# A graph network kernel: the one-hot product in seven parts instead of five, and the update's operations placed later within their step

## The chip, the cores and the metric

One core of one Trainium2 chip. The metric is the device time of one launch in microseconds (us), median of several runs of the same program.

## What is computed

The reference is one message-passing layer with a residual and a layer norm. There are 3125 nodes with 128 features and 103,125 edges sorted by destination.

```
radial = _gaussian_smearing(distances)                 # 50 values per edge
edge_features = concat([x[row], x[col], radial])       # row = src, col = dst
h = silu(edge_features @ Wm1 + bm1)
h = silu(h @ Wm2 + bm2)
messages = h @ Wm3 + bm3
out = segment_sum(messages, col)                       # per destination node
u = silu(concat([x, out]) @ Wu1 + bu1)
u = silu((u @ Wu2 + bu2) @ Wi1 + bi1) @ Wi2 + bi2
return layernorm(x + u)
```

## The kernel before

**Tiles.** The edges are cut into 202 half groups of 512 edges, h = 0 to 201; two make a group of 1024. `P` is x times the first block of Wm1 for all nodes (`p_out` in SBUF, `p_rows` in HBM). The first layer of a half group is the row of `P` of each edge's source node plus a product of `left` and `feat` for the rest.

**Source rows come in two ways.** For seven of every eight half groups GpSimd (POOL in the profile) fetches them: `gather` (line 543) issues four indirect DMAs of 128 rows each into one of eight slots of `rows`, and TensorE transposes the four tiles into PSUM (L698) before the product with `left` (L703). For the half group with k = 1 (`HOT_HALF`) only one of its four tiles is gathered. The other three, 384 edges, are made by multiplication: VectorE compares the edge's source node (`src_b`, broadcast by a DMA of ScalarE's queue) with the 25 blocks of 128 node numbers (`hot_src`, L1264, 25 comparisons of 128x384 per turn), and TensorE multiplies `p_high` and `p_low`, two fp32r halves of `P`, by those one-hot blocks into bank 7 (`sum_hot`, L715, 50 matmuls per turn).

**Turns and steps.** The work of a half group is a step; k = h mod 8 is its place in a turn of eight. Every engine has its own instruction stream with the same steps, and semaphores between them. The first eight steps are written out, then a loop of 19 turns, then a loop of 5 "early" turns (h = 160 to 199), then the last steps. Here is the order inside a step on the engines that matter:
- PE: `first_layer(h)` (transposes L698, product L703); `second_layer(h - 1)` (L725); `window_product` (L770, even k); `sum_over_dst(h - 2)` (L739, and the count L745 for odd k); a part of `sum_hot` (L715) at the end of steps k = 4, 5, 6, 7 and 0. The part made at step k is that which VectorE compared in step k - 1.
- DVE: `h1` (L1284), `take_index(h + 8)` (L1187, which lets POOL gather into the slot just freed), `hot_edges` (L1192, even k), `h2` of h - 1 (L1297), `add_window` (L1221, even k), `count_hot` (L1199) and `take_sums` (L1211, L1213) for odd k, then `hot_src` (L1264) in steps k = 3 to 7.
- ACT: tanh of the first layer (L962), squares (L915), tanh of the second layer (L972), exponentials (L921), the bias fill (L978). In step k = 1 its queue issues the DMA that loads `src_b` for the turn (L985).

**The update in the early turns.** While the last 40 half groups run, the node update of the finished nodes is done beside them, one chunk of 512 nodes per turn: `first_tanh` (ACT, k = 0), `first_silu` (DVE L1227, k = 1), `update_b` (PE L781, k = 2), `second_tanh` (ACT L936 and L937, k = 3), `second_silu` (DVE L1233, k = 4), `update_c` (PE L791, k = 5), `add_x` (DVE L1240, k = 5), `squares_of_y` (ACT L944, k = 6), `sum_squares` (DVE L1246, k = 7). On PE `update_c` stands right behind the first layer of its step; on DVE the update's operations stand behind `hot_src`.

**Split of P.** In the written-out first turn ACT copies `p_high` (L992) and DVE makes `p_low` (L1272), one part of five blocks per step.

**The end.** POOL's last gather is that of h = 200. After the edges the last nodes are updated (lines L781, L791 with `p_out` and `q_out`), and the results are stored.

Of the kernel before, what the change touches and what calls it, by code (L numbers as in the profile page):

```python
# [40 lines left out]
ALU = mybir.AluOpType  # L41
# [12 lines left out]
GT = GROUP // TILE  # L54
SLOTS = 8
HOT_HALF = 1
HOT_PARTS = 5
HOT_TILES = 3
FAR = 8191

# [1 line left out]
def gnn_kernel(nc, x, src, dst, dist, Wm1, bm1, Wm2, bm2, Wm3, bm3, Wu1, bu1, Wu2, bu2, Wi1, bi1,  # L62
# [4 lines left out]
    NB = -(-N // P)  # L67
# [20 lines left out]
    with ExitStack() as ctx:  # L88
# [11 lines left out]
        bank = [ctx.enter_context(nc.psum_tensor(f"bank{n}", [P, HALF], F32)) for n in range(8)]  # L100
# [77 lines left out]
        hot_count = sb("hot_count", [P, 2, WIN])  # L178
        node_i = sb("node_i", [P, NB], I32)
        node = sb("node", [P, NB])  # L180
        PART = NB // HOT_PARTS
        HOT_COLS = HOT_TILES * TILE
        src_b = sb("src_b", [P, HOT_COLS])
        src_hot = sb("src_hot", [P, 2, PART, HOT_COLS], F32R)
# [158 lines left out]
        def loops(h):  # L343

            return not isinstance(h, int)
# [228 lines left out]
        def _(pe):  # L574
# [131 lines left out]
            def sum_hot(r, part):  # L706

                if not loops(r) and part == 0:
                    pe.wait_ge(folded, 1)
                if not loops(r):  # L710
                    pe.wait_ge(low_done, part + 1)
                pe.wait_ge(src_hot_ready, r * HOT_PARTS + part + 1)
                for b in range(PART):
                    for table in (p_high, p_low):
                        mm = nc.tensor.matmul(bank[7][:, 0:HOT_COLS], table[:, part * PART + b, :],  # L715
                                              src_hot[:, part % 2, b, :], start=part == 0 and b == 0 and table is p_high,
                                              stop=True, skip_group_check=True)
                mm.then_inc(hot_summed, 1)

            def second_tiles(k, tiles, filled=False):  # L720
# [62 lines left out]
            def update_c(run, n):  # L783

                at, up = Place(run, n), run[1]
                pe.wait_ge(up["s2_done"], n + 1)
                if not loops(n) and n >= 2:
                    pe.wait_ge(up["y_done"], n - 1)
                for j in range(at.count):
                    m = min(P, at.size - j * P)  # L790
                    mm = nc.tensor.matmul(at.c_bank[0:m, j * D:(j + 1) * D], at.s2[:, j * P:j * P + m],  # L791
                                          wi2c[:, :], start=True, stop=True)
                mm.then_inc(up["c_ps"], 1)

            def step(h, g, g2, g4, k, n=None):

                if loops(h) or h < H:
                    first_layer(h, g2, g4, k)
                if n is not None and k == 5:
                    update_c(early_run, n)  # L800
                if loops(h) or 1 <= h <= H:
                    second_layer(h - 1, (k - 1) % SLOTS)
                if k % 2 == 0 and later(h, 4):
                    window_product(g - 2, (k // 2) % 2)
                if loops(h) or 2 <= h <= H + 1:
                    sum_over_dst(h - 2, g - 1, (k - 2) % SLOTS)
                if n is not None and k == 2:
                    update_b(early_run, n)
                if k >= SLOTS - HOT_PARTS + 1 and (loops(h) or h < SLOTS):
                    sum_hot(g4, k - (SLOTS - HOT_PARTS + 1))  # L810
                if k == 0 and (loops(h) or h == H - 2):
                    sum_hot(g4 - 1, HOT_PARTS - 1)

# [62 lines left out]
        def _(act):  # L876
# [77 lines left out]
            def step(h, r, g2_next, k, n=None):  # L954


                if loops(h) or h < H:
                    size = half_edges(h)
                    act.wait_ge(pre_done, h + 1)
                    if later(h, 2):  # L960
                        act.wait_ge(h1_ready, h - 1)
                    nc.scalar.activation(th1[:, k % 2, 0:size], pre_bank(h, k)[:, 0:size], ACT.Tanh, scale=0.5)\  # L962
                        .then_inc(tanh1_done, 1)
                if loops(h) or h + 2 < H:

                    squares(h + 2, g2_next, (k + 2) % SLOTS)
                if loops(h) or 1 <= h <= H:
                    size = half_edges(h - 1)
                    act.wait_ge(l2_done, h)
                    if later(h, 3):  # L970
                        act.wait_ge(h2_ready, h - 2)
                    nc.scalar.activation(th2[:, (k - 1) % 2, 0:size], l2_ps[(k - 1) % 2][:, 0:size], ACT.Tanh, scale=0.5)\  # L972
                        .then_inc(tanh2_done, 1)
                if loops(h) or h + 2 < H:
                    gaussians(h + 2, (k + 2) % SLOTS)
                if later(h, 2) and (loops(h) or h < H):
                    act.wait_ge(h2_ready, h - 1)
                    nc.scalar.activation(l2_ps[k % 2][:, :].rearrange("p (t d) -> p t d", d=D),  # L978
                                         b2_all[:, :].rearrange("p (a d) -> p a d", a=1).broadcast_to([P, HT, D]),
                                         ACT.Copy).then_inc(b2_filled, 1)  # L980
                if k == HOT_HALF and (loops(h) or h < SLOTS):

                    if loops(h):
                        act.wait_ge(src_hot_ready, r * HOT_PARTS)
                    act.dma_start(src_b[:, :], src_rows[bass.ds(r * 4 + 4, 1), HALF * (HOT_HALF % 2):  # L985
                                                        HALF * (HOT_HALF % 2) + HOT_COLS].broadcast_to([P, HOT_COLS]))\
                        .then_inc(src_b_loaded, 16)
                if not loops(h) and h < HOT_PARTS:
                    bs = slice(h * PART, h * PART + PART)
                    if h == 0:  # L990
                        act.wait_ge(p_done, NCH)
                    nc.scalar.activation(p_high[:, bs, :], p_out[:, bs, :], ACT.Copy).then_inc(high_done, 1)  # L992
                if n is not None and k == 0:
                    act.wait_ge(z_added, h - 4)
                    first_tanh(early_run, n)
                if n is not None and k == 3:
                    second_tanh(early_run, n)
                if n is not None and k == 6:
                    squares_of_y(early_run, n)
# [16 lines left out]
            act.wait_ge(base_done, 1)  # L1016
            with act.If(is_fast(act) > 0):
                for h in range(8):
                    if h == HOT_HALF:
                        act.wait_ge(src_stored, 16)  # L1020
                    step(h, 0, (h + 2) // 4, h)
                with act.Fori(0, LOOPS - EARLY) as i:
                    for k in range(SLOTS):
                        step(i * 8 + (8 + k), i + 1, i * 2 + (2 + (k + 2) // 4), k)
                with act.Fori(0, EARLY) as n:
                    for k in range(SLOTS):
                        h = FIRST_EARLY + k
                        step(n * 8 + h, n + h // 8, n * 2 + (h + 2) // 4, k, n)
                for h in range(H - 2, H + 1):
                    step(h, h // 8, (h + 2) // 4, h % 8)  # L1030
                deviation(early_run)
# [39 lines left out]
        def _(dve):  # L1071
# [183 lines left out]
            def hot_src(h, r, part):  # L1255


                dve.wait_ge(src_b_loaded, r * 16 + 16)
                if part == 0 and loops(r):
                    dve.wait_ge(hot_summed, r * HOT_PARTS)  # L1260
                if part >= 2:
                    dve.wait_ge(hot_summed, r * HOT_PARTS + part - 1)
                for b in range(PART):
                    m = nc.vector.tensor_scalar(src_hot[:, part % 2, b, :], src_b[:, :],  # L1264
                                                node[:, part * PART + b:part * PART + b + 1], None, ALU.is_equal)
                m.then_inc(src_hot_ready, 1)

            def split_p(part):

                dve.wait_ge(high_done, part + 1)  # L1270
                bs = slice(part * PART, part * PART + PART)
                nc.vector.tensor_tensor(p_low[:, bs, :], p_out[:, bs, :], p_high[:, bs, :], ALU.subtract).then_inc(low_done, 1)  # L1272

            def step(h, r, g, k, n=None):
# [35 lines left out]
                    take_sums(g - 1, 1 - s, b)  # L1310
                if not loops(h) and 1 <= h <= HOT_PARTS:
                    split_p(h - 1)
                if k >= SLOTS - HOT_PARTS and (loops(h) or h < SLOTS):
                    hot_src(h, r, k - (SLOTS - HOT_PARTS))
                if n is not None and k == 1:
                    first_silu(early_run, n)
                if n is not None and k == 4:
# [2 lines left out]
                    add_x(early_run, n)  # L1320
                if n is not None and k == 7:
                    sum_squares(early_run, n)

            take_turned()
            center_wi2()
# [133 lines left out]
```

## Time and profile before

| | |
|---|---|
| median of 3 runs | 979.36 us (979.02 to 980.78) |
| the profiled execution | 981.39 us |
| its span, first to last instruction | 979.5 us |
| PE busy | 926.9 us (95%) |
| DVE busy | 762.4 us (78%) |
| ACT busy | 604.0 us (62%) |
| POOL busy | 715.2 us (73%) |
| mean granted TensorE clock | 0.979 |

Busy time is that in which an engine works on an instruction; the rest is idle before the next one, with the cause of most of it named. "Issue" means that the engine waited for nothing that the profile shows. A wait of one engine costs time only where nothing later makes up for it, so the stretches of the execution are read one by one.

### The profile page before, as it was taken

The numbers are of one execution on the slowest core, as the hardware profiler recorded it, in microseconds if no ns is written. First come the engines' busy times: TensorE is split into PE (matmuls) and PEld (weight loads), VectorE is DVE, ScalarE is ACT, GpSimd is POOL, SyncE is SP. The second block draws the span as 40 slices with busy tenths as digits, with TensorE's granted clock in tenths as the row PEclk, the third lists the DMA queues.
The fourth block names the chain that finished last, engine by engine and source line by source line (L and its number), as shares of the span: only waits on it lengthen the run. The fifth ranks groups of instructions, "written<-read, shape, count | busy, mean of one in ns | idle before, by whom it ended". The sixth has DMA issues, their size and how long they took to land.

```text
span 979.5 us, 22842 instructions
## 1 busy us (share of the span) xinstructions
PE 926.9 (95%) x6158; PEld 795.4 (81%) x6158; DVE 762.4 (78%) x1863; ACT 604.0 (62%) x1080; POOL 715.2 (73%) x748
## 2 busy tenths in 40 slices
PE   5899999999999999999989999899989999999994
PEld 5578888888888888888878888788878787887883
DVE  5797887787797788878777778678777778778784
ACT  2576566666666656665655655566655666756744
POOL 6777777777777777777777777777777777777722
PEclk8999999999999999999999999999999999999995
DMA  9844344344444434444443444444443433434402
GB/s 213 231 120 111 106 120 122 102 118 117 119 111 120 120 95 120 123 114 107 119 116 94 122 119 112 103 111 111 117 116 93 121 104 107 123 93 119 120 23 67
DMA packets 67153, 112.60 MB, mean 115 GB/s; under 512 B 19657, under 2 KB 43482, under 8 KB 67134
## 3 DMA queue, kind: packets, MB, share of 16 engines
q1 hardware_dynamic: 37934, 59.02, 21.4%
q0 software_dynamic: 23424, 48.02, 19.7%
q10 hardware_dynamic: 5776, 5.34, 2.5%
q8 instruction: 9, 0.15, 0.1%
q14 instruction: 10, 0.08, 0.0%
HBM read 106.51 MB, written 5.79 MB: 115 GB/s over the span
## 4 chain that ended last, share of the span: by engine, by line
PE 48%; POOL 26%; issue 12%; DVE 6%; DMA 3%; ACT 2%; DVEq 1%; POOLq 0%; SPq 0%; ACTq 0%
POOL rows L543 26%; PE bank L715 13%; PE bank L703 9%; PE bank L725 8%; PE bank L739 8%; PE bank L698 4%; DVE src_hot L1264 3%; DMA rows<-p_rows,index 2%; DMA xn<-in_x_dram 1%; PE bank L770 1%; DVEq L1205 1%; ACT th L972 1%; ACT feat L915 1%; PE bank L791 1%; PE bank L781 1%
## 5 line engine op out<-in xcount | busy, mean ns | idle before, releaser
L543 POOL DMA_INDIRECT rows<-p_rows,index x716 | 692.6, 967 | 220.4 <-issue 205.7
L962 ACT ACTIVATE th<-bank 128x512 f32<-128x512 f32 x202 | 120.5, 596 | 326.5 <-PE bank L703 326.4
L725 PEld LDWEIGHTS bank<-w2half,h 128*128 128x128 f32 x1612 | 209.4, 193 | 102.7 <-issue 101.3
L1284 DVE SCALAR_TENSOR_TENSOR h<-th,bank 128x512 f32<-128x512 f32 x202 | 138.1, 684 | 145.5 <-ACT th L962 142.6
L715 PE MATMUL bank<-src_hot,p_high 128*128 128x384 f32 x625 | 221.3, 354 | 6.8 <-DVE src_hot L1264 6.7
L1264 DVE TENSOR_SCALAR src_hot<-src_b,node 128x384 fp32r<-128x384 f32 x625 | 224.8, 424 | 0.0
L725 PE MATMUL bank<-w2half,h 128*128 128x128 f32 x1612 | 217.2, 278 | 0.4 <-ACT bank L978 0.4
L715 PE MATMUL bank<-src_hot,p_low 128*128 128x384 f32 x625 | 210.9, 337 | 0.0
L739 PE MATMUL bank<-hot,h 128*128 128x64 f32 x1612 | 209.4, 273 | 0.5 <-DVE z L1221 0.5
L703 PE MATMUL bank<-feat,left 128*128 128x512 f32 x404 | 209.2, 600 | 0.0
L739 PEld LDWEIGHTS bank<-hot,h 128*128 128x128 f32 x1612 | 198.0, 193 | 0.7 <-issue 0.7
L1297 DVE SCALAR_TENSOR_TENSOR h<-th,bank 128x512 f32<-128x512 f32 x202 | 137.4, 680 | 40.0 <-ACT th L972 38.9
L921 ACT ACTIVATE feat<-feat,rate 128x512 f32<-128x512 f32 x202 | 145.7, 721 | 0.1
L915 ACT ACTIVATE feat<-near,offset 128x512 f32<-128x512 f32 x202 | 144.1, 713 | 0.0
L972 ACT ACTIVATE th<-bank 128x512 f32<-128x512 f32 x202 | 118.6, 587 | 11.9 <-PE bank L725 11.9
L698 PE MATMUL bank<-ident,rows 128*128 128x128 f32 x716 | 112.8, 276 | 13.7 <-DMA rows<-p_rows,index 13.4
L715 PEld LDWEIGHTS bank<-src_hot,p_high 128*128 128x128 f32 x625 | 117.7, 188 | 9.6 <-DVE src_hot L1264 7.5
L978 ACT ACTIVATE bank<-b_all 128x512 f32<-128x512 f32 x200 | 119.8, 599 | 0.0
L715 PEld LDWEIGHTS bank<-src_hot,p_low 128*128 128x128 f32 x625 | 117.8, 188 | 0.0
L1199 DVE TENSOR_REDUCE hot_count<-hot 128x64 f32<-128x512 f32 x101 | 106.2, 1052 | 0.0
L698 PEld LDWEIGHTS bank<-ident,rows 128*128 128x128 f32 x716 | 85.1, 142 | 22.4 <-issue 18.8
L1192 DVE TENSOR_TENSOR hot<-bank,rel_col 128x512 f32<-128x512 f32 x101 | 68.9, 682 | 0.0
(155 smaller groups left out, 496.6 us busy)
## 6 DMA issues: line engine op xcount, KB each, us to landing
near<-rel_rows SPq DMA_DIRECT2D x101, 256.0 KB
near<-in_edge_weight_dram SPq DMA_DIRECT2D x100, 200.0 KB
rows<-p_rows,index POOLq DMA_INDIRECT x716
src_b<-src_rows ACTq DMA_DIRECT2D x25, 192.0 KB, 3.7
left<-q_rows SPq DMA_DIRECT2D x101, 32.0 KB
p_rows<-p_out SPq DMA_DIRECT2D x6, 256.0 KB, 3.5
q_rows<-q_out SPq DMA_DIRECT2D x6, 256.0 KB
out_dram<-p_out SPq DMA_DIRECT2D x5, 256.0 KB, 2.6
```

The source lines that it names most:

```text
L543: nc.gpsimd.indirect_dma_start(rows[:, s, j, :], None, table, bass.IndirectOffsetOnAxis(ap=index[:, s, j:j + 1], axis=0)).then_inc(gathere ...
L698: nc.tensor.matmul(ps[:, j * TILE:(j + 1) * TILE], rows[:, k, j, :], ident[:, :], is_transpose=True, start=j == 0 and not hot_tile(h, k), ...
L703: nc.tensor.matmul(ps[:, 0:n], left[:, s, :], feat[:, s, at:at + n], start=False, stop=True, skip_group_check=True).then_inc(pre_done, 1)
L715: mm = nc.tensor.matmul(bank[7][:, 0:HOT_COLS], table[:, part * PART + b, :], src_hot[:, part % 2, b, :], start=part == 0 and b == 0 and t ...
L725: mm = nc.tensor.matmul(l2_ps[k][:, j * D:(j + 1) * D], h1[:, k, j * TILE:(j + 1) * TILE], w2half[:, :], start=False, stop=True, skip_grou ...
L739: return nc.tensor.matmul(agg_ps[:, 0:WIN], h2_tile, hot[:, s, t, :], start=t == 0, stop=True, skip_group_check=True)
L915: nc.scalar.activation(feat[:, s, at:at + HALF], near[:, s, at:at + HALF], ACT.Square, bias=offset[:, :]).then_inc(square_done, 1)
L921: nc.scalar.activation(feat[:, s, at:at + HALF], feat[:, s, at:at + HALF], ACT.Exp, scale=rate[:, :])\
L972: nc.scalar.activation(th2[:, (k - 1) % 2, 0:size], l2_ps[(k - 1) % 2][:, 0:size], ACT.Tanh, scale=0.5)\
L1264: m = nc.vector.tensor_scalar(src_hot[:, part % 2, b, :], src_b[:, :], node[:, part * PART + b:part * PART + b + 1], None, ALU.is_equal)
L1284: nc.vector.scalar_tensor_tensor(out=h1[:, k % 2, 0:size], in0=th1[:, k % 2, 0:size], scalar=1.0, in1=pre_bank(h, k)[:, 0:size], op0=ALU.a ...
L1297: nc.vector.scalar_tensor_tensor(out=h2[:, (k - 1) % 2, 0:size], in0=th2[:, (k - 1) % 2, 0:size], scalar=1.0, in1=l2_ps[(k - 1) % 2][:, 0: ...
```

## The change

The product is cut into seven parts of 3, 4, 3, 4, 3, 4 and 4 blocks (`part_blocks`). DVE compares part p in step k = p + 1, and PE multiplies it in step k = p + 2, so that steps k = 2 to 7 and the next k = 0 each have a part. The load of `src_b` moves one step earlier on ACT, from k = 1 to k = 0, and in the first turn its wait for `src_stored` with it; it still waits until the previous turn's comparisons are done. In the early turns PE's `update_c` moves from behind the first layer to behind `sum_over_dst`, ahead of the part; on DVE `hot_src` moves behind the update's operations. The split of `P` in the first turn follows the seven parts.

```diff
-HOT_PARTS = 5
+HOT_PARTS = 7
@@ buffers
-        PART = NB // HOT_PARTS
+        PART = -(-NB // HOT_PARTS)
+        part_blocks = [range(NB * p // HOT_PARTS, NB * (p + 1) // HOT_PARTS) for p in range(HOT_PARTS)]
@@ PE sum_hot
-                for b in range(PART):
+                for n, b in enumerate(part_blocks[part]):
                     for table in (p_high, p_low):
-                        mm = nc.tensor.matmul(bank[7][:, 0:HOT_COLS], table[:, part * PART + b, :],
-                                              src_hot[:, part % 2, b, :], start=part == 0 and b == 0 and table is p_high,
-                                              stop=True, skip_group_check=True)
+                        mm = nc.tensor.matmul(bank[7][:, 0:HOT_COLS], table[:, b, :], src_hot[:, part % 2, n, :],
+                                              start=b == 0 and table is p_high, stop=True, skip_group_check=True)
@@ PE step
-                if n is not None and k == 5:
-                    update_c(early_run, n)
                 if loops(h) or 1 <= h <= H:
                     second_layer(h - 1, (k - 1) % SLOTS)
...
                 if n is not None and k == 2:
                     update_b(early_run, n)
-                if k >= SLOTS - HOT_PARTS + 1 and (loops(h) or h < SLOTS):
-                    sum_hot(g4, k - (SLOTS - HOT_PARTS + 1))
+                if n is not None and k == 5:
+                    update_c(early_run, n)
+                if k >= 2 and (loops(h) or h < SLOTS):
+                    sum_hot(g4, k - 2)
@@ ACT step
-                if k == HOT_HALF and (loops(h) or h < SLOTS):
+                if k == 0 and (loops(h) or h < SLOTS):
...
-                    bs = slice(h * PART, h * PART + PART)
+                    bs = slice(part_blocks[h].start, part_blocks[h].stop)
@@ ACT, first turn
-                    if h == HOT_HALF:
+                    if h == 0:
                         act.wait_ge(src_stored, 16)
@@ DVE hot_src, split_p
-                for b in range(PART):
-                    m = nc.vector.tensor_scalar(src_hot[:, part % 2, b, :], src_b[:, :],
-                                                node[:, part * PART + b:part * PART + b + 1], None, ALU.is_equal)
+                for n, b in enumerate(part_blocks[part]):
+                    m = nc.vector.tensor_scalar(src_hot[:, part % 2, n, :], src_b[:, :], node[:, b:b + 1], None, ALU.is_equal)
-                bs = slice(part * PART, part * PART + PART)
+                bs = slice(part_blocks[part].start, part_blocks[part].stop)
@@ DVE step
-                if k >= SLOTS - HOT_PARTS and (loops(h) or h < SLOTS):
-                    hot_src(h, r, k - (SLOTS - HOT_PARTS))
                 if n is not None and k == 1:
                     first_silu(early_run, n)
...
                     sum_squares(early_run, n)
+                if k >= 1 and (loops(h) or h < SLOTS):
+                    hot_src(h, r, k - 1)
```

## Rows read from the trace of the kernel before

**Rows 1.** Page: costliest groups; busy us, mean ns of one, idle before and cause.

```profile
L543 POOL DMA_INDIRECT rows<-p_rows,index x716 | 692.6, 967 | 220.4 <-issue 205.7
...
L1264 DVE TENSOR_SCALAR src_hot<-src_b,node 128x384 fp32r<-128x384 f32 x625 | 224.8, 424 | 0.0
```

**Rows 2.** Timeline, POOL, first and last gather; start, duration, engine, line, instruction.

```profile
28.90 0.94 POOL L543 DMA_INDIRECT rows<-p_rows,index  x1 [2.46 <-DMA p_rows<-p_out]
...
938.47 0.94 POOL L543 DMA_INDIRECT rows<-p_rows,index  x1 [0.30 <-issue]
```

**Rows 3.** Timeline, PE: first-layer product of four half groups with k = 1.

```profile
120.70 0.59 PE L703 MATMUL bank<-feat,left 128*128 128x512 f32 x1
...
399.56 0.59 PE L703 MATMUL bank<-feat,left 128*128 128x512 f32 x1
...
802.61 0.59 PE L703 MATMUL bank<-feat,left 128*128 128x512 f32 x1
...
916.65 0.59 PE L703 MATMUL bank<-feat,left 128*128 128x512 f32 x1
```

**Rows 4.** Waits of PE from 60 to 500 us; us in total, times, longest.

```profile
PE bank L715 <- DVE src_hot L1264: 4.5, 11, 1.1
```

**Rows 5.** Waits of PE from 500 to 760 us.

```profile
PE bank L698 <- DMA rows<-p_rows,index: 12.3, 8, 3.4
```

**Rows 6.** Waits of PE from 760 to 950 us, the early turns.

```profile
PE bank L791 <- DVE xg L1233: 5.3, 5, 1.1
PE bank L715 <- DVE src_hot L1264: 1.4, 5, 0.4
```

**Rows 7.** Timeline, PE, third early turn, parts of steps k = 2, 4, 5.

```profile
846.72 1.08 PE L781 MATMUL bank<-xg,wui 128*128 128x512 f32 x2
847.63 0.60 PE L698 MATMUL bank<-ident,rows 128*128 128x128 f32 x4
...
854.52 0.44 PE L715 MATMUL bank<-src_hot,p_high 128*128 128x384 f32 x1 [0.26 <-DVE src_hot L1264]
...
858.94 1.16 PE L791 MATMUL bank<-wi2c,xg 128*128 128x128 f32 x8 [1.12 <-DVE xg L1233]
...
861.70 0.42 PE L715 MATMUL bank<-src_hot,p_high 128*128 128x384 f32 x1
...
863.55 0.60 PE L698 MATMUL bank<-ident,rows 128*128 128x128 f32 x4
```

**Rows 8.** Timeline, PE and POOL: a gather's end and the transposes that need it.

```profile
717.28 0.94 POOL L543 DMA_INDIRECT rows<-p_rows,index  x1 [0.30 <-issue]
...
719.81 0.65 PE L698 MATMUL bank<-ident,rows 128*128 128x128 f32 x4
```

**Rows 9.** Timeline, PE, around 514 us: the longest wait for a gather.

```profile
514.31 0.63 PE L698 MATMUL bank<-ident,rows 128*128 128x128 f32 x4 [3.41 <-DMA rows<-p_rows,index]
```

**Rows 10.** Timeline, PE: transposes of the last gathered half group, h = 200.

```profile
949.43 0.60 PE L698 MATMUL bank<-ident,rows 128*128 128x128 f32 x4
```

**Rows 11.** Timeline, DVE, the same turn, end of k = 1 and k = 3.

```profile
845.35 0.68 DVE L1227 SCALAR_TENSOR_TENSOR xg<-xg,z 128x512 f32<-128x512 f32 x1
...
852.74 1.73 DVE L1264 TENSOR_SCALAR src_hot<-src_b,node 128x384 fp32r<-128x384 f32 x5
```

**Rows 12.** Timeline, ACT's queue, the same turn, k = 1.

```profile
843.25 0.34 ACTq L985 DMA_DIRECT2D src_b<-src_rows  x1
```

**Rows 13.** Line L985: time from issue to landing.

```profile
DMA to landing us min/median/max: 3.3/3.7/5.5
```

**Rows 14.** Gathers by line, 840.6 to 852.7 us (no `hot_src`), then 852.7 to 875.4 us.

```profile
L543 POOL DMA_INDIRECT rows<-p_rows,index x11 | 10.4, 944 | 3.4 <-issue 3.4
...
L543 POOL DMA_INDIRECT rows<-p_rows,index x19 | 18.5, 972 | 5.8 <-issue 5.8
```

**Rows 15.** Timeline, POOL, two gathers of the second of these stretches.

```profile
854.93 0.94 POOL L543 DMA_INDIRECT rows<-p_rows,index  x1 [0.30 <-issue]
...
857.43 1.02 POOL L543 DMA_INDIRECT rows<-p_rows,index  x1 [0.30 <-issue]
```

## The prediction

> **What bounds the kernel now.** I read the page first: PE is busy 95% of the span, POOL only 73%. But the idle time of POOL before its gathers is almost all "issue", about 0.30 us ahead of each [rows 1]. So the second view is POOL's timeline. The first gather from `p_rows` starts at 28.90 us, the last ends at 938.47 + 0.94 = 939.41 us [rows 2], and 716 of them lie between: 910.5 / 716 = 1.272 us each, with no other gap. POOL is never stopped by anyone. A turn has 7 x 4 + 1 = 29 gathers, so POOL needs 29 x 1.272 = 36.9 us per turn, whatever PE does. That is a floor for everything but the end.
>
> The third view is PE's pace, taken from the product of the half group with k = 1. From 120.70 to 399.56 us there are eight turns, 34.9 us each; from 802.61 to 916.65 us there are three, 38.0 us each [rows 3]. Set against 36.9 this gives three stretches. Up to about 500 us PE is faster than POOL and eats the lead POOL had at the start; its waits are for comparisons of DVE [rows 4]. From 500 to 760 us it has caught up and waits for gathers, 12.3 us in all [rows 5]: POOL is the bound. From 760 us, in the early turns, PE has the update's matmuls too and is slower than POOL; no wait for a gather is left, and the waits are for `second_silu`, 5.3 us, and for comparisons, 1.4 us [rows 6]. So PE falls behind: the last gather ends at 939.41 us, its transposes start at 949.43 us [rows 10], 10.0 us later. How little it could be is shown at 718.22 us: that gather's end (717.28 + 0.94) is followed by its transposes at 719.81 us without a wait [rows 8], 1.6 us later. So only some 8.4 us of the 979.5 us are in reach of a change that doesn't touch POOL.
>
> **The change part by part.** PE's matmuls stay the same in number. What moves is where they stand and what they wait for.
>
> (1) `update_c` behind `sum_over_dst`. Today it stands idle 1.12 us for `second_silu` [rows 7]. The model ends a group about 0.17 us after the next one starts (846.72 + 1.08 against 847.63), so the true loss is 1.3 us. At its new place 1.8 us of other matmuls stand ahead of it (858.94 to 861.70 is 2.8, less its own 1.0), more than the wait, and `second_silu`, which today ends at about 858.9 us, no longer has 1.7 us of comparisons ahead of it on DVE. The wait is gone: 5 x 1.3 us. Next late is nothing on PE. On DVE `add_x` waits for an `update_c` that ends 1.8 - 1.3 = 0.5 us later than today, and behind it are queued the 3 comparisons of part 4, which PE wants only at the end of the next step, over 4 us later.
>
> (2) Five parts of 5 into seven of 3 and 4. One product costs (863.55 - 861.70) / 5 = 0.37 us per block [rows 7]; 25 blocks stay 9.2 us per turn. Two more bursts bring a start each; bounds 0 to 0.2 us per turn, I take 0 to 0.1. What goes is the wait for the first part at k = 4: 0.26 us as the profile counts it, 0.4 us with the same 0.17 [rows 7]. It arises because DVE starts comparing only in k = 3 while PE has run three light steps. A new one could come at k = 2. In an early turn DVE's `first_silu` ends at 846.0 us [rows 11]; three comparisons at 1.73 / 5 = 0.35 us each take it to 847.0. PE, behind `update_b`, is due at 847.6 [rows 7]. In an ordinary turn both are absent: 845.35 + 1.04 = 846.4 against 846.7. Margins of 0.6 and 0.3 us: no wait, but a thin one; bounds 0 to 0.5 us per turn, I take 0.
>
> (3) `src_b` one step earlier. Its DMA is issued at 843.25 us in k = 1 [rows 12]; a step earlier is about 838.5 us. It lands 3.3 to 5.5 us after issue, median 3.7 [rows 13], at 842 to 844, and DVE wants it at 845.35 or later. It costs nothing; if it landed 1.5 us later than ever here, DVE would hold h1 of k = 2 and PE behind it. ACT's queue now waits there for DVE's last comparison of the turn before; behind the wait stand ACT's tanh and squares of k = 1, not wanted for 3 us. In the first turn DVE compares in steps 1 and 2 already, and `take_index` behind it feeds POOL. From DVE's order I count about 1 to 2 us more delay in steps 2 to 4, and POOL's slack there is of that size; bounds 0 to 1 us once, I take 0.3 us.
>
> (4) POOL itself. Gathers away from `hot_src` take 944 ns, those in the stretch with bursts 972 ns on average [rows 14]; the mean of all is 967 [rows 1]. The comparisons cost POOL 23 ns x 716 = 16 us of the span today. Their total time is the same after the change (625 of them), only spread over seven steps. I take no change; bounds -2 to +2 us, and more in a rival below. The Trainium skill, "SBUF — State Buffer", in the section on its two separate sides, says that a VectorE instruction in a two-port mode locks GpSimd out of the shared port pair and that it then cannot write DMA descriptors. The trace agrees in kind with 28 ns per gather.
>
> **The sum.** PE's early turn falls from 38.0 to 38.0 - 1.3 - 0.4 = 36.3 us, 0.6 us under POOL's 36.9. So in the early turns PE should follow POOL, as it does from 500 to 760 us, and the transposes of h = 200 start soon after the last gather. Earliest: 939.41 + 1.6 = 941.0 us. A late landing such as that of 514 us, which kept PE idle for 3.41 us [rows 9], would make it 944.4, and PE recovers only 0.6 us per turn. I take 942.1, one late landing half made up. Behind this point the span has 979.5 - 949.43 = 30.1 us, less one block (four in the last part, not five), 0.4 us: 29.7. With 0.3 us for the start: 942.1 + 29.7 + 0.3 = 972.1 us of span, 7.4 us less. The profiled execution took 981.39 us for its 979.5 us span and lies 2.0 us over the median of 979.36; taken off the median the forecast is 972.0 us. Bounds: 970.6 with the earliest landing and no stall at the start, 974.3 with the late one; with 2 us on POOL either way, 969 to 976.
>
> Most of what PE gains is not seen: its ordinary turns were never the bound over the whole, since POOL sets 36.9.
>
> **The rivals.** (A) DVE stays late, and PE's early turn ends near 37.3 us, still over POOL. For it: DVE now has the update's operation ahead of the comparisons in four steps of an early turn, and the margin at k = 2 is 0.6 us. Against it: DVE is idle over a fifth of the time. A gain of 0.7 x 5 + 0.4 = 3.9 us: 975.5.
> (B) The waits only change their name: what `update_c` and part 0 no longer wait for, the later parts do, since DVE's order is new. This is also the case that the change does not do what it says. Then PE's turn stays 38.0 us and only the block counts: 979.0, no change to be measured. Against it: PE wants part 3 about 4 us after `second_silu` ends.
> (C) Slower: POOL, the floor, is slowed by the bursts. A long gather costs 0.08 us more, 1.02 against 0.94 [rows 15]; 23 ns of mean over 944 says that about 8 of 29 gathers per turn are hit. Seven bursts of 1.0 to 1.4 us over a gather period of 1.27 could hit up to 11, and if each burst, locked in step with POOL, held up two gathers, 14. At 14 the turn grows by 6 x 0.08 = 0.5 us, 12 us over 25 turns: 984. It turns the sign from about 13 hits. For it: PE, DVE and POOL will now run in lockstep for twelve turns, so the hits repeat. Against it: total comparison time is unchanged. The Trainium skill's page "SBUF — State Buffer", same section, has the lock held for the whole instruction; by it, too, a hit is bounded by one comparison.
>
> **How the numbers follow.** Forecast 0.67, A 0.17, B 0.09, C 0.07. Faster by over 0.2% (below 977.4) are the forecast and A: 0.84. Within 0.2%, which is about what a measurement of this kernel can tell from no change, is B: 0.09. Slower is C: 0.07. The range reaches from 969.3 to 977.0: it takes in A and the bounds on POOL, and leaves out B and C.
>
> **What would show it.** Right: no wait of L791 for `second_silu`, waits of L698 for gathers also between 760 and 940 us, the last gather still ending near 939.4 us and the transposes of h = 200 within 1.6 to 5 us of it; the mean gather near 967 ns; no waits of L715 for comparisons in k = 2 above 0.3 us. Wrong: a mean gather of 985 ns or more (C), spacing of k = 1 over 37 us from 800 to 917 us with waits for DVE (A, B), or a last gather that ends later because POOL waited for an index at the start.

## The result, and the profile after

| | before | changed |
|---|---|---|
| median | 979.63 us (979.02 to 981.12, 5 runs) | 974.75 us (973.26 to 975.35, 5 runs) |
| profiled execution | 981.39 us, span 979.5 | 973.26 us, span 971.4 |
| mean granted TensorE clock | 0.979 | 0.988 |

The ratio is 0.9944, 95% interval 0.993 to 0.9959: the change makes the kernel 4 to 7 us faster. The same kernel timed again on another occasion gave 0.9928 (0.9912 to 0.9943), 5.6 to 8.6 us: the two series put the gain at 5.5 and 7.0 us. The profiled execution of the first series is the fastest of its five and shows 8.1 us less span; 1.7 us of that is only an earlier start of the gathers.

The page of the changed kernel, the costliest groups, to be set beside [rows 1] (the gather is now L544):

```profile
L544 POOL DMA_INDIRECT rows<-p_rows,index x716 | 694.6, 970 | 220.1 <-issue 207.9
...
L1264 DVE TENSOR_SCALAR src_hot<-src_b,node 128x384 fp32r<-128x384 f32 x625 | 230.6, 427 | 0.0
```

GpSimd's first and last gather, against [rows 2], and PE's transposes of h = 200, against [rows 10], from the timeline:

```profile
27.17 0.94 POOL L544 DMA_INDIRECT rows<-p_rows,index  x1 [0.81 <-DMA p_rows<-p_out]
...
940.13 0.95 POOL L544 DMA_INDIRECT rows<-p_rows,index  x1 [0.30 <-issue]
...
942.84 0.63 PE L699 MATMUL bank<-ident,rows 128*128 128x128 f32 x4 [0.37 <-DMA rows<-p_rows,index]
```

The gathers take 941.08 - 27.17 = 913.9 us, 3.4 us more than before. But the last transposes start 1.8 us behind the last gather, not 10.0. PE's pace, the product of four half groups with k = 1, against [rows 3]:

```profile
118.40 0.59 PE L704 MATMUL bank<-feat,left 128*128 128x512 f32 x1
...
324.28 0.59 PE L704 MATMUL bank<-feat,left 128*128 128x512 f32 x1
...
800.31 0.59 PE L704 MATMUL bank<-feat,left 128*128 128x512 f32 x1
...
910.60 0.59 PE L704 MATMUL bank<-feat,left 128*128 128x512 f32 x1
```

Six ordinary turns take 34.3 us each (34.9 before), three early turns 36.8 each (38.0 before). 36.8 is no longer PE's own pace. PE's waits from 760 to 950 us, against [rows 6], are of one kind:

```profile
PE bank L699 <- DMA rows<-p_rows,index: 2.3, 5, 1.2
```

There is no wait for `second_silu` and none for comparisons. From 500 to 760 us the waits for gathers are as large as in [rows 5], but shorter and more frequent:

```profile
PE bank L699 <- DMA rows<-p_rows,index: 12.5, 21, 1.1
```

One gap on GpSimd is new. The timeline near its start:

```profile
53.64 1.13 POOL L544 DMA_INDIRECT rows<-p_rows,index  x1 [0.30 <-issue]
56.41 0.94 POOL L544 DMA_INDIRECT rows<-p_rows,index  x1 [1.64 <-DVE index L1187]
```

1.64 us instead of 0.30: GpSimd waited for the index that DVE writes in step 2 of the first turn. DVE's timeline there shows what stood ahead of it:

```profile
53.87 1.08 DVE L1264 TENSOR_SCALAR src_hot<-src_b,node 128x384 fp32r<-128x384 f32 x3
54.87 0.67 DVE L1283 SCALAR_TENSOR_TENSOR h<-th,bank 128x512 f32<-128x512 f32 x1
55.47 0.16 DVE L1187 TENSOR_SCALAR index<-src_col 128x4 int32<-128x4 int32 x1
```

**The books of the two traces.** The start gives -1.7 us; the gap +1.3; longer gathers, (970 - 967) ns x 716, +2.1; PE's lag at the last gather, 10.0 to 1.8, -8.3; the stretch from there to the end, 30.1 to 28.6, -1.5. Together -8.1. Of the last 1.5 us the block fewer is 0.35. Most of the rest is TensorE's clock. Here are the last two groups of L739 before:

```profile
958.99 1.72 PE L739 MATMUL bank<-hot,h 128*128 128x64 f32 x8
961.22 1.09 PE L739 MATMUL bank<-hot,h 128*128 128x64 f32 x4 [0.51 <-DVE z L1221]
```

and after, the same matmuls:

```profile
952.07 1.06 PE L739 MATMUL bank<-hot,h 128*128 128x64 f32 x8
953.63 0.63 PE L739 MATMUL bank<-hot,h 128*128 128x64 f32 x4 [0.50 <-DVE z L1221]
```

1.1 us less for the same work. Before, the granted clock was 1.00 (2.4 GHz) up to 959 us, 0.60 on the mean from 959 to 960 and 0.50 (1.2 GHz) from then on, so most of this work ran at the lower level. After, it stayed at 1.00 up to 954 us, was 0.68 on the mean from 954 to 955 and 0.50 from then on, so the same work ran at the upper level. In both executions PE had just waited for ACT (0.40 us) and for DVE (0.8 us); why the clock fell sooner in one of them is not shown. Nothing ties this 1.1 us to the change: in the four traces of the next two sections, of kernels with the change or a part of it, the stretch from the last transposes to the end takes 28.6 to 29.7 us.

### The profile page after: what moved, and what is told of

The parts are those of the page before. It is cut to its first block, busy times and chain, and to the rows that moved or that the text cites. A ratio compares the mean times of both kernels' runs of the same rounds, so it can differ in the third digit from the quotient of the medians.

```text
span 971.4 us, 22946 instructions
## 1 busy us (share of the span) xinstructions
PE 924.4 (95%) x6158; PEld 786.4 (81%) x6158; DVE 766.8 (79%) x1865; ACT 604.9 (62%) x1082; POOL 717.2 (74%) x748
## 4 chain that ended last, share of the span: by engine, by line
PE 47%; POOL 31%; issue 11%; DMA 6%; DVE 2%; SPq 1%; ACT 1%; POOLq 0%; ACTq 0%; DVEq 0%
POOL rows L544 31%; PE bank L716 12%; PE bank L704 10%; PE bank L725 9%; PE bank L739 9%; PE bank L699 5%; DMA rows<-p_rows,index 5%; PE bank L770 1%; DMA feat<-in_dst_dram 1%; SPq L432 1%; ACT th L962 1%; DMA rel_rows<-dst_f 1%; PE bank L688 0%; PE bank L781 0%; PE bank L605 0%
## 5 line engine op out<-in xcount | busy, mean ns | idle before, releaser
L544 POOL DMA_INDIRECT rows<-p_rows,index x716 | 694.6, 970 | 220.1 <-issue 207.9
L1264 DVE TENSOR_SCALAR src_hot<-src_b,node 128x384 fp32r<-128x384 f32 x625 | 230.6, 427 | 0.0
L716 PE MATMUL bank<-src_hot,p_high 128*128 128x384 f32 x625 | 227.1, 363 | 0.1
L725 PE MATMUL bank<-w2half,h 128*128 128x128 f32 x1612 | 214.6, 276 | 0.4 <-ACT bank L978 0.4
L739 PE MATMUL bank<-hot,h 128*128 128x64 f32 x1612 | 207.6, 272 | 0.5 <-DVE z L1221 0.5
L739 PEld LDWEIGHTS bank<-hot,h 128*128 128x128 f32 x1612 | 196.2, 192 | 0.6 <-issue 0.6
L1296 DVE SCALAR_TENSOR_TENSOR h<-th,bank 128x512 f32<-128x512 f32 x202 | 137.4, 680 | 30.7 <-ACT th L972 30.1
L699 PE MATMUL bank<-ident,rows 128*128 128x128 f32 x716 | 113.1, 276 | 20.5 <-DMA rows<-p_rows,index 19.7
L699 PEld LDWEIGHTS bank<-ident,rows 128*128 128x128 f32 x716 | 82.9, 141 | 40.6 <-issue 29.0
```

Source lines behind the costliest of these rows:

```text
L544: nc.gpsimd.indirect_dma_start(rows[:, s, j, :], None, table, bass.IndirectOffsetOnAxis(ap=index[:, s, j:j + 1], axis=0)).then_inc(gathere ...
L699: nc.tensor.matmul(ps[:, j * TILE:(j + 1) * TILE], rows[:, k, j, :], ident[:, :], is_transpose=True, start=j == 0 and not hot_tile(h, k), ...
L716: mm = nc.tensor.matmul(bank[7][:, 0:HOT_COLS], table[:, b, :], src_hot[:, part % 2, n, :], start=b == 0 and table is p_high, stop=True, s ...
L725: mm = nc.tensor.matmul(l2_ps[k][:, j * D:(j + 1) * D], h1[:, k, j * TILE:(j + 1) * TILE], w2half[:, :], start=False, stop=True, skip_grou ...
L739: return nc.tensor.matmul(agg_ps[:, 0:WIN], h2_tile, hot[:, s, t, :], start=t == 0, stop=True, skip_group_check=True)
L1264: m = nc.vector.tensor_scalar(src_hot[:, part % 2, n, :], src_b[:, :], node[:, b:b + 1], None, ALU.is_equal)
```

## The experiments

### The change once more

> The changed kernel once more. My theory: GpSimd's gathers are the floor, and the change only lets TensorE keep up with them in the last five turns. It expects 5 to 6 us under the kernel before, the last gather ending near 940 us, the transposes of half group 200 within 3 us of it, a mean gather of 967 to 971 ns. The rival, that the seven parts made the gathers slower (970 against 967 ns in the first trace), expects 970 ns or more again.

973.21 us, ratio 0.9928 (0.9912 to 0.9943). The page's mean gather is 968 ns and the last gather ended at 939.84 us, with the transposes 1.7 us behind. GpSimd's waits for an index show 0.3 us at most between 50 and 110 us:

```profile
POOL rows L544 <- DVE index L1187: 0.9, 3, 0.3
```

So neither the gap of 1.3 us nor the 970 ns belongs to every execution of the change. Whether they are what separates 5.5 from 7.0 us is not shown: one execution of each series was traced, and the intervals of the two series overlap.

### One part of the change at a time

Only `update_c` moved, on the kernel before:

```diff
                 if loops(h) or h < H:
                     first_layer(h, g2, g4, k)
-                if n is not None and k == 5:
-                    update_c(early_run, n)
...
                 if n is not None and k == 2:
                     update_b(early_run, n)
+                if n is not None and k == 5:
+                    update_c(early_run, n)
```

> The kernel before with TensorE's update_c moved behind sum_over_dst and nothing else; five parts. My theory: an early turn falls from 38.0 by 1.3 to 36.7 us, just under GpSimd's 36.9, so most of the gain is there already: transposes of half group 200 some 3 to 5 us behind the last gather instead of 10, 5 us less in all. The rival, that the parts bring the gain, expects 1 us or less.

973.85 us, ratio 0.9926 (0.991 to 0.9942): as much as the whole change. PE's timeline, k = 1 of two early turns:

```profile
800.77 0.59 PE L703 MATMUL bank<-feat,left 128*128 128x512 f32 x1
...
912.17 0.59 PE L703 MATMUL bank<-feat,left 128*128 128x512 f32 x1
```

That is 37.1 us per turn over three, 38.1 in the first and 36.6 in the other two. PE's waits from 760 to 950 us read:

```profile
PE bank L698 <- DMA rows<-p_rows,index: 2.6, 2, 1.3
PE bank L715 <- DVE src_hot L1264: 1.1, 4, 0.3
```

Of its two waits for gathers one lies in that first turn (1.32 us at 809.20 us). Behind it PE keeps its own pace of 36.6 us, where 36.7 was expected. GpSimd is level with it: its gathers there take 958 ns and its turn 36.6 us, against 986 ns and 37.4 us up to 839 us. So 36.9 us is the mean of a floor that moves by some tenths of a microsecond, with the comparisons unchanged. PE no longer falls behind:

```profile
939.15 1.05 POOL L543 DMA_INDIRECT rows<-p_rows,index  x1 [0.30 <-issue]
...
943.66 0.60 PE L698 MATMUL bank<-ident,rows 128*128 128x128 f32 x4
```

The transposes of h = 200 start 3.5 us behind the last gather's end.

Only the parts and the earlier `src_b`; `update_c` and the order on DVE as before (the edit is against the changed kernel):

```diff
+                if n is not None and k == 5:
+                    update_c(early_run, n)
                 if loops(h) or 1 <= h <= H:
                     second_layer(h - 1, (k - 1) % SLOTS)
...
-                if n is not None and k == 5:
-                    update_c(early_run, n)
...
+                if k >= 1 and (loops(h) or h < SLOTS):
+                    hot_src(h, r, k - 1)
                 if n is not None and k == 1:
                     first_silu(early_run, n)
...
-                if k >= 1 and (loops(h) or h < SLOTS):
-                    hot_src(h, r, k - 1)
```

> Seven parts and the earlier load of src_b, but update_c behind the first layer and the comparisons ahead of the update's operations on VectorE, as before. My theory: an early turn falls by 0.5 us to 37.4 and stays over 36.9; 2.5 us from five turns, 0.4 from the smaller last part, less 1 us from GpSimd's wait at the start: 2 us less than before, between the two kernels. The rival, that the parts bring the gain, expects 5 us.

976.42 us, ratio 0.9954 (0.9937 to 0.997): 2.9 to 6.2 us less than before, against 2 us expected. Its early turns:

```profile
800.58 0.59 PE L704 MATMUL bank<-feat,left 128*128 128x512 f32 x1
...
912.75 0.59 PE L704 MATMUL bank<-feat,left 128*128 128x512 f32 x1
```

37.4 us per turn, the number expected, but not for the reason expected. The transposes of h = 200 start at 945.33 us, only 2.2 us behind the last gather's end at 943.16. So PE was not falling behind GpSimd here: GpSimd's own turn was 37.4 us too. Its gathers from 800 to 912 us, by line, first in this run:

```profile
L544 POOL DMA_INDIRECT rows<-p_rows,index x87 | 85.7, 985 | 26.5 <-issue 24.1 <-DVE index L1187 2.4
```

and then in the kernel before:

```profile
L543 POOL DMA_INDIRECT rows<-p_rows,index x89 | 86.2, 969 | 27.1 <-issue 27.1
```

985 ns against 969 (973 and 967 in the two traces of the whole change). PE's waits from 760 to 950 us are small, 2.1 us for `second_silu`, 1.1 us for `first_silu` and 0.9 us for gathers: PE and GpSimd ran level. That the longer gathers are hits which repeat because the two run level was not tested. The gain is more than expected because the lag goes almost whole, from 10.0 to 2.2 us. The expectation counted only what PE loses in the early turns, but part of the lag is there when they begin: the transposes of h = 160 start 4.7 us behind their gather's end before (754.96 to 759.61 us) and 1.6 us behind it here (755.95 to 757.53 us). Part of the 7.8 us is given up again: the mean gather is 974 ns over the kernel, not 967, and the gathers take 915.2 us from first to last instead of 910.5.

Both orders, five parts (the comparisons also stand behind the update's operations on DVE):

> Five parts, with both changes of order: update_c late on TensorE, comparisons behind the update's operations on VectorE. My theory: like the run with update_c alone, 5 us less than before; the order on VectorE brings nothing of its own. The rival expects 1 to 2 us less than that run, as VectorE's second_silu comes 1.7 us earlier.

975.0 us, ratio 0.994 (0.9921 to 0.9959). It cannot be told from `update_c` alone. The order on DVE brings nothing that shows.

So `update_c` alone brings all of the gain and the seven parts alone more than half, and they don't add: each takes PE's lag (6.6 us of it in the trace of the first, 7.8 us in that of the second, 8.3 us with both), and there was only one lag to take.

### What the change takes off TensorE's path

Both kernels without the fourth gather of every half group that gathers four, from the second turn on; the fourth tile then holds old rows.

```diff
-                for j in range(first, HT):
+                for j in range(first, HT if not loops(h) or first else HT - 1):
...
-                    else:
-                        before = g4 * (16 * HT)
+                    elif loops(h):
+                        before = g4 * (16 * (HT - 1))
+                    elif h < 8:
+                        before = 0
+                    else:
+                        before = 16 * HT + (g4 - 1) * (16 * (HT - 1))
```

> The kernel before without the fourth gather of every half group that gathers four, from the second turn on: 22 gathers per turn instead of 29, so that tile holds old rows and is not what the reference wants. GpSimd then needs 28 us per turn and is no floor. My theory: TensorE's own pace shows everywhere, 34.9 us per ordinary turn and 38.0 per early turn, no wait for gathers, about 962 us. The rival, that GpSimd was no floor, expects 979 us.

> The changed kernel with the same seven gathers left out per turn; that tile holds old rows. My theory: 34.3 us per ordinary and 36.3 per early turn, about 943 us, 18 to 20 us under the kernel before with 22 gathers: this is what the change takes off TensorE's path, of which 5 to 7 us are seen with 29 gathers. The rival, that the change is worth 5 to 7 us with or without the floor, expects 956 us.

962.1 and 942.92 us, one execution each beside 978.87 us for the kernel before: both as expected to the microsecond. The kernel before, with 22 gathers, k = 1 of an ordinary and an early stretch:

```profile
119.25 0.59 PE L707 MATMUL bank<-feat,left 128*128 128x512 f32 x1
...
572.06 0.59 PE L707 MATMUL bank<-feat,left 128*128 128x512 f32 x1
...
784.14 0.59 PE L707 MATMUL bank<-feat,left 128*128 128x512 f32 x1
...
898.16 0.59 PE L707 MATMUL bank<-feat,left 128*128 128x512 f32 x1
```

and the changed one:

```profile
118.03 0.59 PE L708 MATMUL bank<-feat,left 128*128 128x512 f32 x1
...
564.37 0.59 PE L708 MATMUL bank<-feat,left 128*128 128x512 f32 x1
...
772.13 0.59 PE L708 MATMUL bank<-feat,left 128*128 128x512 f32 x1
...
880.43 0.59 PE L708 MATMUL bank<-feat,left 128*128 128x512 f32 x1
```

Over 13 ordinary turns 34.83 and 34.33 us, over three early ones 38.0 and 36.1. The change is worth 19.2 us to TensorE, and 5 to 7 us where GpSimd has to make 29 gathers per turn. The other 12 to 14 us are, in the main, waits for gathers: over the whole span PE's rise from 13.4 us in 10 waits before to 19.7 us in 36 with the change. With the 0.17 us that the prediction found the profile to leave out of a wait, that is 10.7 us. The rest is not accounted for.

### Who lengthens the gathers

The changed kernel with one comparison per part from the second turn on, 7 per turn instead of 25; the other blocks hold old contents:

```diff
-                for n, b in enumerate(part_blocks[part]):
+                for n, b in enumerate(part_blocks[part][:1] if loops(r) else part_blocks[part]):
```

> The changed kernel with only the first comparison of each part from the second turn on: 7 per turn instead of 25, the other blocks multiply old contents, so the rows made by the product are not the reference's. My theory: VectorE's comparisons hold GpSimd up, so the mean gather falls from about 969 to 950 ns and GpSimd's turn from 36.9 to 36.3 us; 13 us less, about 960 us. The rival, that other traffic lengthens the gathers, expects 965 ns or more and 973 us.

964.54 us, one execution. The page:

```profile
L544 POOL DMA_INDIRECT rows<-p_rows,index x716 | 685.7, 958 | 219.5 <-issue 206.6
```

958 ns: shorter than 970, but not the 950 expected, and 964.5 us instead of 960. With under a third of the comparisons (193 of 625 are left), half of the lengthening over 944 ns is left. So it is not in proportion to the comparisons' time. That comparisons lengthen gathers at all, the run shows.

The changed kernel with the same comparison in a form that takes an operand from PSUM, a block of ones in an unused part of bank 6:

```diff
+        ones_ps = bank[6][:, WIN:WIN + HOT_TILES * TILE]
...
-                    m = nc.vector.tensor_scalar(src_hot[:, part % 2, n, :], src_b[:, :], node[:, b:b + 1], None, ALU.is_equal)
+                    m = nc.vector.scalar_tensor_tensor(out=src_hot[:, part % 2, n, :], in0=src_b[:, :], scalar=node[:, b:b + 1],
+                                                       in1=ones_ps, op0=ALU.is_equal, op1=ALU.mult)
...
                 link(nc.vector.tensor_copy(win_const, win[:, :]))
+                link(nc.vector.memset(ones_ps, 1.0))
```

> The changed kernel with each comparison written as one instruction of another form: is_equal with the node number, then times a block of ones that lies in PSUM (scalar_tensor_tensor), same result. The h instructions of this form, 0.60 us for 512 columns, did not lengthen gathers. My theory: a comparison of 384 columns takes 0.45 us instead of 0.33, VectorE 3 us more per turn, which its idle time covers; gathers fall to 944 to 950 ns and GpSimd's turn to 36.2 us; TensorE's early turn of 36.3 to 36.6 is then level with it; 958 to 964 us. The rival, that any VectorE work beside a gather lengthens it, expects more than 970 ns and 974 us or more.

960.09 us, ratio 0.9802 (0.9771 to 0.9833): the fastest kernel here that does all the work, 19 us under the kernel before and, by the two series of the changed kernel, 12 to 14 us under that. Its groups, by line:

```profile
L545 POOL DMA_INDIRECT rows<-p_rows,index x716 | 678.8, 948 | 222.3 <-issue 204.2 <-DVE index L1188 14.8 <-DMA p_rows<-p_out 3.3
L1265 DVE SCALAR_TENSOR_TENSOR src_hot<-src_b,node,bank 128x384 fp32r<-128x384 f32 x625 | 342.4, 607 | 0.0
```

DVE works 112 us more (342.4 against 230.6) and the kernel is faster, because each of 716 gathers takes 948 ns instead of 970:

```profile
29.34 0.94 POOL L545 DMA_INDIRECT rows<-p_rows,index  x1 [3.34 <-DMA p_rows<-p_out]
...
926.17 0.94 POOL L545 DMA_INDIRECT rows<-p_rows,index  x1 [0.30 <-issue]
```

From first to last they take 897.8 us, 16.1 us less than in the changed kernel, and PE's transposes of h = 200 start 2.8 us behind the last of them. The rule of "SBUF — State Buffer" in the Trainium skill, section "SBUF: two separate sides", is a lock that a VectorE instruction in a two-port mode takes from GpSimd. The trace agrees in kind: the slower form, with an operand in PSUM, leaves the gathers at 948 ns. What a gather loses is 0.08 us in [rows 15], less than one comparison lasts.

The same form on the kernel before, five parts and its orders:

> The kernel before, five parts and its orders, with the comparisons in the form with the block of ones in PSUM. My theory: the gathers fall to 948 ns here too, but TensorE's early turn stays at 38 us or more, with longer waits for five comparisons of 0.52 us in a row, so nothing is gained or some is lost: 976 to 984 us. The rival, that GpSimd's floor alone sets the time, expects 963 us.

998.14 us, ratio 1.0166 (1.0148 to 1.0184): slower, by more than was expected (976 to 984 us). Its gathers take 948 ns too, but PE's waits over the span read:

```profile
PE bank L716 <- DVE src_hot L1265: 34.1, 27, 2.1
PE bank L792 <- DVE xg L1234: 9.6, 5, 2.0
```

The first line is about one wait per turn, for the first of the five parts. Here it is in an ordinary turn, with DVE's burst of five that it waits for:

```profile
135.42 2.71 DVE L1265 SCALAR_TENSOR_TENSOR src_hot<-src_b,node,bank 128x384 fp32r<-128x384 f32 x5
...
138.18 0.44 PE L716 MATMUL bank<-src_hot,p_high 128*128 128x384 f32 x1 [1.23 <-DVE src_hot L1265]
```

In an early turn the wait for `second_silu` comes on top, and the turn takes 40.9 us (809.84 to 932.51 us over three). The last gather ends at 937.57 us, but the transposes of h = 200 start only at 963.85 us: the lag is 26.3 us. So the shorter gathers alone are worth nothing while PE is late. Here the change under study is worth a great deal: with its parts and orders the slower comparisons find room, 1.0166 against 0.9802, some 36 us. Which of its parts does this was not taken apart.

### The start, and a plainer form of the comparison

The changed kernel with the first turn's comparisons one step later, behind `take_index`:

```diff
                 if loops(h) or h + 8 < H:
                     take_index(h + 8, g + 4, k)
+                if not loops(h) and 2 <= h < SLOTS:
+                    hot_src(h, r, h - 2)
...
-                if k >= 1 and (loops(h) or h < SLOTS):
+                if k >= 1 and loops(h):
                     hot_src(h, r, k - 1)
+                if not loops(h) and h == 7:
+                    hot_src(h, r, 6)
```

> The changed kernel with the first turn's comparisons placed one step later, behind take_index, so that GpSimd's index is never behind them; all else as it is. In the first trace GpSimd lost 1.34 us to this, in the second 0.09. My theory: no gap of GpSimd's above 0.4 us, first gather to last 910.5 to 911.5 us, 0 to 1.3 us less than the changed kernel, ratio to the kernel before 0.992 to 0.994. The rival, that the first turn's stall matters little against what varies from run to run, expects no difference that the intervals show.

977.51 us, ratio 0.9959 (0.9945 to 0.9974), against 0.992 to 0.994 expected. That is no better than the changed kernel, and worse than its second series (0.9912 to 0.9943); from its first (0.993 to 0.9959) it can't be told. GpSimd's gaps were moved, not removed:

```profile
83.52 0.94 POOL L544 DMA_INDIRECT rows<-p_rows,index  x1 [0.78 <-DVE index L1187]
89.42 0.95 POOL L544 DMA_INDIRECT rows<-p_rows,index  x1 [0.87 <-DVE index L1187]
...
97.66 0.99 POOL L544 DMA_INDIRECT rows<-p_rows,index  x1 [2.29 <-DVE index L1187]
```

Now PE waits for comparisons in six of the first turn's steps (5.6 us between 50 and 110 us, none in the changed kernel), and the index that GpSimd needs comes behind PE's work on the slot that it frees, eight half groups earlier.

> The run with the PSUM operand and the first turn's comparisons placed behind take_index as well. My theory: the two gaps of GpSimd near the start go, 1 us; 959 us. The rival expects 960 us: TensorE's waits for comparisons, not GpSimd, set the end now.

The same edit on the kernel with the block of ones: 972.0 us, ratio 0.991 (0.9893 to 0.9927), where 959 us was expected: about 11 us worse than without it (0.9802). GpSimd's wait for an index rises from 14.8 to 25.5 us over the span. Six gaps between 66 and 104 us, the longest 3.7 us, are 10.9 us over the usual 0.30 each, and none is as long afterwards: that is the loss. Until the lead of eight slots has been built, about 100 us into the span, a microsecond lost by PE is lost by GpSimd, and so by the kernel.

> The changed kernel with src_b copied once per turn to PSUM and each comparison reading it there, one operand and one operation as before; first turn as in the last run. My theory: the gathers are as short as with the block of ones, 945 to 950 ns, and a comparison of 384 columns takes 0.42 to 0.45 us, less than the 0.52 of the form with two inputs, so TensorE waits less for comparisons: 956 to 959 us. The rival, that the number of SBUF operands doesn't decide but the kind of instruction, expects gathers of 965 ns and more, and 972 us.

`src_b` copied to PSUM once per turn, the comparison as before with that as its one tensor operand, and the first turn's edit: 980.46 us, ratio 0.9989 (0.9977 to 1.0001), where 956 to 959 us was expected. Its groups:

```profile
L546 POOL DMA_INDIRECT rows<-p_rows,index x716 | 682.0, 953 | 233.7 <-issue 198.4 <-DVE index L1189 32.2 <-DMA p_rows<-p_out 3.1
L1269 DVE TENSOR_SCALAR src_hot<-bank,node 128x384 fp32r<-128x384 f32 x625 | 343.1, 609 | 0.9
```

The gathers are at 953 ns, so the same kind of instruction no longer lengthens them once its operand lies in PSUM: the kind does not decide. But a comparison takes as long as with two inputs (609 against 607 ns), not less, and the copy comes on top. That the time is this bad is mostly the first turn's edit: the gaps of GpSimd before 110 us are 12.7 us over the usual 0.30 each (1.1 us in the kernel with the block of ones). The copy without that edit was not tried.

## Why the prediction came out as it did

**The bound.** Right: GpSimd's gathers are a floor of 36.9 us per turn, and only the lag of PE behind the last gather was in reach. The runs with 22 gathers show it: 19.2 us off PE's path, 5 to 7 seen. The prediction laid the whole lag of 10.0 us to the early turns; 4.7 us of it were there when they began.

**Step (1).** Right. The wait of 1.12 us is gone, and `add_x` did no harm. Alone it brings the whole gain.

**Step (2).** Right in size. An ordinary turn fell by 0.5 us and an early one, without the floor, to 36.1 us (36.3 in the sum). No wait for comparisons came at k = 2. What the sum did not say is that the two steps share one gain. It subtracted both from 38.0, although 1.3 us alone carries a turn to 36.7, under the floor; the second step then adds nothing. The number was not hurt by this, since the sum ended at the floor, but a reader would have expected each part to be needed.

**Step (3).** `src_b` in time: right, no wait for it. The first turn: the term was 0.3 us with bounds of 0 to 1, and the trace shows 1.3 in one execution and 0.1 in another. The mechanism was the one named, and the bound was too tight. One of the signs that the prediction had set down for being wrong did come in the first trace: the last gather ended at 941.08 us, not 939.4, in part because GpSimd had waited for an index at the start.

**Step (4) and the sum.** GpSimd's gathers were taken as unchanged; they cost 2.0 us more in one trace and 0.4 in the next, inside the 2 us of the bound. The lag was put at 942.1 - 939.4 = 2.7 us and was 1.8. The end was put at 29.7 us and was 28.6, by the clock. And the gathers began 1.7 us earlier than before, which was not in the sum. So the span of 971.4 us against 972.1 forecast is partly luck: 1.0 us at the first turn and 2.0 us of longer gathers were missing, and 0.9 us of lag, 1.1 us at the end and 1.7 us at the start made up for them. The forecast was a gain of 7.4 us. The measured ones are 5.5 (4.0 to 6.9) and 7.0 (5.6 to 8.6), so the size was 0.4 to 1.9 us too large. The terms that were put too low are the first turn and the gathers' length.

**The rivals.** A (PE stays over the floor) did not occur: PE waits for gathers in the early turns. B did not occur. C, gathers slowed by bursts in lockstep, did not happen with the whole change (968 and 970 ns against 967). The run with the seven parts alone shows longer gathers at a small size, 985 ns in its early turns against 969, (985 - 969) x 29 = 0.5 us per turn over the kernel before. But seven bursts are not needed for it: with five parts and `update_c` late, gathers took 986 ns in one early turn and 958 in the next ones. What comparisons cost GpSimd was for the most part there in the kernel before, and taking it out was worth more than the change.

## What to carry to other kernels

GpSimd was busy for 73% of the span and was the bound: its idle time was nearly all "issue", 0.3 us before each of its instructions, and with fewer of them the kernel got faster. Such an engine is to be taken as full, whatever its busy share says. Divide the time from its first to its last such instruction by their number, and set that against the others' pace turn by turn. Gains on another engine count only up to that floor, so two edits that each reach it don't add. And look at what lengthens the floor's own instructions: here a slower form of a VectorE instruction bought 12 to 14 us.

## What was not expected of the hardware

- The lengthening of gathers beside comparisons is not in proportion to them: 25 comparisons per turn gave 968 to 970 ns, 7 gave 958, 25 with an operand in PSUM 948, and gathers far from any 944. Whether the first of a burst weighs more than the others was not tested. With the same comparisons, the mean of a stretch went from 958 to 986 ns within one execution.
- A comparison with its only tensor operand in PSUM takes 609 ns for 384 columns, and with one operand in SBUF and one in PSUM 607 ns, against 427 ns with all in SBUF: the faster pace goes as soon as one operand is in PSUM, and a second operand, in SBUF, costs nothing more.
- The same matmuls at the end took 1.1 us longer in one trace than in the other, since the granted clock fell from 1.00 to 0.50 soon after they began in the one and only behind them in the other, after the same waits of PE.
